# Stacking tile 0 by selection products on TensorE, from rows loaded once in natural order, with products on zeros between the first score products

## The chip, the cores and the metric

The kernel runs on all 8 cores of one Trainium2 chip. Each core takes 8 of the 64 batches and a full copy of the expert weights; the cores exchange nothing. The time of a run is the device time of the slowest core in microseconds. It is a little more than the longest span from first to last instruction, since something lies around the instructions. TensorE (PE), VectorE (DVE), ScalarE (ACT), GpSimd (POOL) and SyncE (SP, here only a queue that issues DMAs) run their own instruction streams and meet at semaphores.

## The reference, cut to what matters

```python
x = x + tanh(g_xattn) * attention(layernorm(x), ctx, ctx)      # 8 heads of 8 channels, softmax over 256 positions
x = x + tanh(g_ffn) * experts(layernorm(x))                    # 32 experts, the top 8 per token
# attention: q, k, v are (batch, 64 channels, 256); scores of a head are q^T k over its 8 channels
# experts:   silu(x Wg^T) * (x Wu^T) * routing weight, then Wd
```

`x` and `ctx_2048` are (64, 64, 256). The layer norm is over the last axis, so in natural order it is one mean and one deviation per partition. Only the queries are normalised; keys and values are the context as it comes.

## The kernel before

**Tiles and steps.** A core has 512 rows of 256 values, in 4 tiles of 128 rows. A tile holds 16 heads of 8 rows. A step takes 4 heads (its 4 jobs), so there are 16 steps, and steps 4t to 4t+3 belong to tile t. The attention loop runs `it` from -2 to 15. In pass `it` TensorE makes the scores of step it+2 (L864), moves the maxima of step it+1 into the query operand (`transpose_maxima`, L897 and L900), makes the transposed scores of step it (L876) and sums the values of step it-1 (L922). VectorE takes 4 maxima per pass (L645) out of a ring of 3 PSUM banks, ScalarE 4 exponentials (L523). `both_scores(it, 0)` and `both_scores(it, 1)` are the two halves of a pass, 2 jobs each.

**Stacks.** fp32r products lose low bits, so each operand is split into a high and a low part. The stacks `qs` and `ks` hold 4 partitions per channel: for a query high, low, high and a last slot for the maximum; for a key high, high, low and 1.0. One product over 32 partitions then gives a head's scores.

**Tile 0** is the special case, since nothing can start without it. The host ships it already stacked (`qk_stack`, three copies of each row, 128 KB for the queries and 128 KB for the keys of each of its 4 steps). SP loads six of the eight blocks, ScalarE's queue the keys of steps 0 and 1. Each step's block of queries then has its own moments (`moments(0)` to `moments(3)`, L620 and L623), its own deviation on GpSimd (`deviation`, L369 and L371), its normalisation (`normalise_stacked`), the low-part rounding on ScalarE (`part_of_keys`, `part_of_queries`, L490 and L494) and a subtraction on VectorE (L632, L636) or GpSimd (`stacked_keys`, `stacked_queries`).

**Tiles 1 to 3** are loaded in natural order (`tokens_in` L307, `keys_in` L310), normalised and split there, and stacked by 6 DMAs from SBUF to SBUF each (`stack_keys`, `stack_queries`). Their moments are taken by VectorE between the maxima of passes -2 to 0. For tile 1 ScalarE makes `xn` and `q_hi` (L507, L510) after GpSimd has worked out `minus` and `shift` (`offsets`), GpSimd the low parts.

**Order on SP's queue:** six blocks of tile 0, constants, rows and keys of tile 1, values, rows and keys of tile 2, values, router, gates, rows and keys of tile 3, rows of tile 0 (for the residual), then the six stacking DMAs of tile 1, which wait for their data one by one, then weights, values and the stacks of tiles 2 and 3 in turn.

**Products on zeros.** TensorE multiplies a zero tile 20 times at the start, 5 times after the first deviation and 3 times ahead of the first scores (`keep_awake`, `AWAKE`). `AWAKE[3]` is 0, so there are none in the loop.

**After the loop** come the expert products: 12 half units (L968), then 24 chunks of gate, up and down products (L968, L1008), in order on TensorE.

Of the kernel before, what the change touches and what calls it, by code (L numbers as in the profile page):

```python
# [44 lines left out]
COLUMNS = GROUPS + TILES - 1  # L45
# [3 lines left out]
AWAKE = (20, 5, 3, 0)  # L49
# [6 lines left out]
def flamingo_block(nc, qk_stack, k_stack, v_cols, x_rows, w_all, eye_marks, router, gates, out_rows):  # L56
    with ExitStack() as ctx:  # L57
# [17 lines left out]

        minus = sb("minus", [P, COLUMNS])
        shift = sb("shift", [P, COLUMNS])
        marks = sb("marks", [P, 2])
        vals = sb("vals", [P, TILES, KT, HEADS_TILE, VW])
        xin = sb("xin", [P, TILES, L])  # L80
        knat = sb("knat", [P, TILES - 1, L])

        stats = sb("stats", [P, COLUMNS, 6])
        mv = sb("mv", [P, COLUMNS, 2])
        rstd = sb("rstd", [P, COLUMNS])
        xn = sb("xn", [P, TILES - 1, L])
        q_hi = sb("q_hi", [P, TILES - 1, L], F32R)
        q_lo = sb("q_lo", [P, TILES - 1, L], F32R)  # L90
        k_hi = sb("k_hi", [P, TILES - 1, L], F32R)
        k_lo = sb("k_lo", [P, TILES - 1, L], F32R)

        part_q = sb("part_q", [P, GROUPS, L], F32R)
        part_k = sb("part_k", [P, GROUPS, L], F32R)
# [36 lines left out]
        raw = [x[:, n * TOKENS:(n + 1) * TOKENS].rearrange("p (m l) -> p m l", m=2) for x in (sl, su) for n in range(2)]  # L132
        xs = [hf[:, n * L:(n + 1) * L] for n in range(GROUPS)]

# [6 lines left out]
        st_ps = [bank[BANKS + i][:].rearrange("p (a q) -> p a q", a=KT) for i in range(BANKS)]  # L141
        mt_ps, rt_ps = bank[6][:, 0:L], bank[6][:, L:2 * L].rearrange("p (t h e) -> p t h e", t=TILES, h=2)
# [20 lines left out]
        qs_zero = [sem(f"qs_zero{t}") for t in range(1, TILES)]  # L163
# [10 lines left out]
        marks_in = sem("marks_in")  # L174
        raw_q_in = [sem(f"raw_q_in{n}") for n in range(GROUPS)]
        raw_k_in = [sem(f"raw_k_in{n}") for n in range(GROUPS)]
        xs_done = [sem(f"xs_done{n}") for n in range(GROUPS)]
        part_q_done = sem("part_q_done")
        part_k_done = sem("part_k_done")
        qs_done = [sem(f"qs_done{n}") for n in range(GROUPS)]  # L180
        ks_done = [sem(f"ks_done{n}") for n in range(GROUPS)]
        xn_done = [sem(f"xn_done{t}") for t in range(1, TILES)]
        q_hi_done = [sem(f"q_hi_done{t}") for t in range(1, TILES)]
        q_lo_done = sem("q_lo_done")
        k_hi_done = [sem(f"k_hi_done{t}") for t in range(1, TILES)]
        k_lo_done = sem("k_lo_done")
# [93 lines left out]
        DEVIATIONS = [(0, 1), (1, 2), (2, 4), (4, 5), (5, 7)]  # L280
        OFFSETS = [(2, 4), (4, 5)]
# [9 lines left out]
        def _(sp):  # L291
# [5 lines left out]
            def part_rows(part, t):  # L297
                return f32(part[:, t - 1, :])
# [10 lines left out]
            def keys_in(t):  # L309
                sp.dma_start(knat[:, t - 1], k_stack[t - 1, 0::SLOTS_D]).then_inc(k_in[t], 16)  # L310

            def stack_queries(t):
                sp.wait_ge(qs_zero[t - 1], 1)
                sp.wait_ge(q_hi_done[t - 1], 1)
                sp.dma_start(slot(qs, 0, t), part_rows(q_hi, t)).then_inc(q_stacked[t], 16)
                sp.dma_start(slot(qs, 2, t), part_rows(q_hi, t)).then_inc(q_stacked[t], 16)
                sp.wait_ge(q_lo_done, t)
                sp.dma_start(slot(qs, 1, t), part_rows(q_lo, t)).then_inc(q_stacked[t], 16)
# [815 lines left out]
```

## Time and profile before

| | |
|---|---|
| median of 3 runs | 180.7 us (179.76 to 181.14) |
| profiled execution, its own time | 181.28 us |
| its longest span (core 2) | 179.5 us |
| spans of the eight cores | 176.7 to 179.5 us |
| PE busy on core 2 | 165.0 us, 92% |
| DVE, ACT, POOL busy | 138.3, 99.8, 83.1 us |

The profiled execution took 1.8 us more than its longest span. The page is that of core 2. Busy time says which engine has little left; the chain of waits says which one sets the end; the timeline of a stretch says why. An L number is a line of the kernel. In a timeline a row is: start, duration, engine, line, operation, output<-input, shapes, count of merged instructions, and in brackets the idle time before it and who ended it. `SPq` and `ACTq` are queues that issue DMAs.

### The profile page before, as it was taken

What the parts mean: (1) busy time and instruction counts of PE and PEld (TensorE: products, weight loads), DVE (VectorE), ACT (ScalarE), POOL (GpSimd) and SP (SyncE); (2) the same over time, 40 slices, a digit from 0 to 9 for tenths busy, and PEclk for the clock granted to TensorE, in tenths of its full rate; (3) what the DMA queues carried; (4) which work ended last, traced back from release to release, by engine and by line L of the source; (5) the groups of instructions that cost most, each with busy time, mean ns of one, the idle gap of its engine ahead of it and who ended that gap; (6) DMA issues with size and microseconds to landing.
All of it is one profiled execution on the core that took longest, in us unless ns stands there. A gap on an engine that the chain in (4) does not pass through costs nothing. (4 is left out here: it accounts for less than half of the span.)

```text
span 179.5 us, 3596 instructions; the slowest of 8 cores (176.7 to 179.5 us)
## 1 busy us (share of the span) xinstructions
PE 165.0 (92%) x1304; PEld 133.8 (75%) x1304; DVE 138.3 (77%) x245; ACT 99.8 (56%) x197; POOL 83.1 (46%) x87
## 2 busy tenths in 40 slices
PE   7467999999899899899989999999999999999991
PEld 7345655655656666799978888888888888888891
DVE  5478959989899878477884688888888888874453
ACT  3427868988998887556446444444444444453210
POOL 5459999948709625010004444555555554440000
PEclk9955569999999999999999999999999999999999
DMA  4882379999420321100000422333200000000003
GB/s 118 190 252 77 117 163 286 381 375 393 171 88 4 94 84 36 53 4 2 0 0 4 148 93 67 109 105 94 88 4 0 0 0 2 5 0 0 0 0 117
DMA packets 10353, 16.71 MB, mean 93 GB/s; under 512 B 1504, under 2 KB 6880, under 8 KB 10336
## 3 DMA queue, kind: packets, MB, share of 16 engines
q1 hardware_dynamic: 9616, 15.97, 28.8%
q10 hardware_dynamic: 720, 0.53, 1.0%
q8 instruction: 10, 0.16, 0.4%
q14 instruction: 7, 0.06, 0.1%
HBM read 13.60 MB, written 0.52 MB: 79 GB/s over the span
## 5 line engine op out<-in xcount | busy, mean ns | idle before, releaser
L433 POOL TENSOR_TENSOR w_lo<-ws,w_hi 128x768 fp32r<-128x768 f32 x24 | 48.6, 2024 | 50.0 <-ACT w_hi L544 49.3
L645 DVE TENSOR_REDUCE mt<-bank 128x2 fp32r<-128x512 f32 x64 | 41.1, 682 | 5.9 <-PE bank L864 5.5
L968 PE MATMUL bank<-xh,w_hi 128*128 128x512 f32 (+1 forms) x120 | 42.6, 355 | 0.0
L968 PE MATMUL bank<-xl,w_hi 128*128 128x512 f32 (+1 forms) x120 | 41.9, 349 | 0.0
L968 PE MATMUL bank<-xh,w_lo 128*128 128x512 f32 (+1 forms) x120 | 41.7, 348 | 0.0
L768 DVE TENSOR_TENSOR hf<-su,wb 128x512 f32<-128x512 f32 (+1 forms) x30 | 38.8, 1296 | 0.1
L523 ACT ACTIVATE pr<-bank 128x512 f32<-128x512 f32 x64 | 35.1, 598 | 5.9 <-PE bank L876 5.4
L554 ACT ACTIVATE sl<-bank 128x512 f32<-128x512 f32 (+1 forms) x30 | 15.2, 511 | 40.5 <-PE bank L968 40.5
L760 DVE TENSOR_TENSOR su<-sl,bank 128x512 f32<-128x512 f32 (+1 forms) x30 | 17.3, 578 | 17.9 <-issue 9.1
L1008 PE MATMUL bank<-w_hi,ks 128*128 128x256 f32 x96 | 26.9, 281 | 0.7 <-DVE qs L752 0.7
L1008 PE MATMUL bank<-w_lo,ks 128*128 128x256 f32 x96 | 26.9, 280 | 0.0
L1008 PE MATMUL bank<-w_hi,qs 128*128 128x256 f32 x96 | 26.9, 280 | 0.0
L968 PEld LDWEIGHTS bank<-xh,w_lo 128*128 128x128 f32 x120 | 22.6, 188 | 3.2
L968 PEld LDWEIGHTS bank<-xh,w_hi 128*128 128x128 f32 x120 | 22.6, 188 | 2.8 <-issue 0.4
L968 PEld LDWEIGHTS bank<-xl,w_hi 128*128 128x128 f32 x120 | 22.6, 188 | 2.2
L864 PE MATMUL bank<-ks,qs 32*128 32x256 f32 x128 | 21.2, 379 | 2.9 <-DVE mt L645 2.5
L752 DVE TENSOR_TENSOR qs<-hf,ks 128x512 fp32r<-128x512 f32 (+1 forms) x30 | 20.3, 678 | 3.0 <-ACT ks L561 1.9
L561 ACT CAST ks<-hf 128x512 fp32r<-128x512 f32 (+1 forms) x30 | 15.9, 534 | 11.8 <-DVE hf L768 11.8
L876 PE MATMUL bank<-qm,ks 32*128 32x256 f32 x128 | 19.0, 362 | 1.4 <-ACT qm L516 1.0
L1008 PEld LDWEIGHTS bank<-w_hi,ks 128*128 128x128 f32 x96 | 18.1, 189 | 1.7 <-issue 0.9
L876 PEld LDWEIGHTS bank<-qm,ks 32*128 32x128 f32 x128 | 11.2, 201 | 10.5 <-issue 6.8
L922 PE MATMUL bank<-pr,vals 128*32 128x256 f32 x256 | 18.0, 401 | 0.9 <-DVE xl L684 0.9
(97 smaller groups left out, 217.6 us busy)
## 6 DMA issues: line engine op xcount, KB each, us to landing
ws<-in_w_all SPq DMA_DIRECT2D x24, 384.0 KB, 3.7
vals<-in_v_cols SPq DMA_DIRECT2D x3, 512.0 KB, 9.2
ks<-k_hi SPq DMA_DIRECT2D x6, 128.0 KB, 6.2
qs<-q_hi SPq DMA_DIRECT2D x6, 128.0 KB, 5.4
su<-in_qk_stack SPq DMA_DIRECT2D x4, 128.0 KB, 5.6
xin<-in_x_rows SPq DMA_DIRECT2D x4, 128.0 KB, 4.9
knat<-in_k_stack SPq DMA_DIRECT2D x3, 128.0 KB, 5.1
vals<-in_v_cols SPq DMA_DIRECT2D x1, 384.0 KB, 5.9
```

The costliest lines, as they stand in the source:

```text
L433: pool.tensor_tensor(w_lo[:, c % WEIGHT_RING, :], ws[:, c % STAGE_RING, :], f32(w_hi[:, c % WEIGHT_RING, :]), ALU.subtract).then_inc(w_lo_ ...
L523: act.activation(pr[:, s % SCORE_RING, TURNED[p]], st_ps[n % BANKS], ACT.Exp, scale=SCALE)\
L561: act.copy(hh[:, c % H_RING, tokens_of(n)], hf[:, place_of(n)]).then_inc(hh_done, 1)
L645: dve.tensor_reduce(mt2[:, s % SCORE_RING, :, row], s_ps[(JOBS * s + j) % BANKS], AX_X, ALU.max, negate=True).then_inc(max_done, 1)
L752: dve.tensor_tensor(hl[:, c % H_RING, tokens_of(n)], hf[:, place_of(n)], f32(hh[:, c % H_RING, tokens_of(n)]), ALU.subtract).then_inc(hl_d ...
L760: dve.tensor_tensor(su[:, place_of(n)], sl[:, place_of(n)], up_ps(n), ALU.mult).then_inc(su_done, 1)
L768: dve.tensor_tensor(hf[:, place_of(n)], su[:, place_of(n)], wb[:, tokens_of(n)], ALU.mult).then_inc(hf_done, 1)
L864: last = pe.matmul(s_ps[m % BANKS][:, a, :], qs[rows_of(j), s, a * P:(a + 1) * P], ks[rows_of(j), s, :], start=True, stop=True)
L876: last = pe.matmul(st_ps[n % BANKS][:, a, :], ks[rows_of(j), s, a * P:(a + 1) * P], qm[rows_of(j), s % SCORE_RING, :], start=True, stop=True)
L922: last = pe.matmul(pv_ps[QUAD * j:QUAD * (j + 1), :], vals[:, t, a, s % GROUPS * JOBS + j, :], pr[:, s % SCORE_RING, j, a, :], start=(a == ...
L968: last = pe.matmul(ps, w[:, r, col], x[:, k, tokens], start=(k == 0 and w is w_hi and x is xh), stop=(k == KT - 1 and w is w_lo))
L1008: last = pe.matmul(acc[t // 2][:, t % 2, :], h[:, c % H_RING, t * P:(t + 1) * P], w[:, r, DOWN:DOWN + L], start=(c == 0 and t % 2 == 0 and ...
```

## The change

Tile 0 is no longer loaded stacked. Its rows come once in natural order (`tokens_in(0)` is now SP's first DMA, and the late load of the same rows is gone), its keys once on ScalarE's queue (rows `0::4` of the host's stacked array). It gets one `moments`, one deviation, one normalisation and one split into high and low. TensorE then builds the stacks: for each of the 4 steps and for keys and queries, two products by selection matrices (`pick_hi`, `pick_lo`, zeros with ones placed from the identity) into PSUM, 16 products in all. VectorE copies the queries of steps 0 and 1 out, ScalarE those of 2 and 3 and all keys (adding 1.0 to the last slot by a bias). The slots' order changes (query high, high, low; key low, high, high).

Products on zeros: 18, then 4 after the key picks, 2 after the query picks, then 6 in each half of passes -2 and -1 and 3 in each half of passes 0 and 1, which is 36 in the loop.

The order on SP's queue changes too: `stack_keys(1)` and `stack_queries(1)` now stand ahead of `tokens_in(3)` and `keys_in(3)`. VectorE takes the moments of tile 1 after maximum 1 of pass -2, of tile 2 after maximum 1 of pass -1, of tile 3 after maximum 3 of pass -1.

```diff
-AWAKE = (20, 5, 3, 0)
+AWAKE = (18, 4, 2, 6, 3)
...
-        DEVIATIONS = [(0, 1), (1, 2), (2, 4), (4, 5), (5, 7)]
-        OFFSETS = [(2, 4), (4, 5)]
+        DEVIATIONS = [(0, 1), (1, 2), (2, 4)]
+        MOMENTS_AT = {(-2, 1): 1, (-1, 1): 2, (-1, 3): 3}
...
-            sp.dma_start(raw[0][:, 0, :], qk_stack[0, :, 0]).then_inc(raw_q_in[0], 16)
-            sp.dma_start(raw[1][:, 0, :], qk_stack[1, :, 0]).then_inc(raw_q_in[1], 16)
-            for n in range(2, GROUPS):
-                sp.dma_start(raw[n][:, 0, :], qk_stack[n, :, 0]).then_inc(raw_q_in[n], 16)
-                sp.dma_start(raw[n][:, 1, :], qk_stack[n, :, 1]).then_inc(raw_k_in[n], 16)
+            tokens_in(0)
             sp.dma_start(consts[:], eye_marks).then_inc(consts_in, 16)
             tokens_in(1)
             keys_in(1)
...
             sp.dma_start(g3[:], gates.partition_broadcast(P)).then_inc(gates_in, 16)
+            stack_keys(1)
+            stack_queries(1)
             tokens_in(3)
             keys_in(3)
-            tokens_in(0)
-            stack_keys(1)
-            stack_queries(1)
...
# GpSimd
             pool.memset(f32(nothing[:]), 0.0).then_inc(nothing_set, 1)
+            pool.memset(f32(pick_hi[:]), 0.0).then_inc(pick_zero, 1)
+            pool.memset(f32(pick_lo[:]), 0.0).then_inc(pick_zero, 1)
+            ones(1)
+            deviation(0, 1)
...
+            ones(2)
+            deviation(1, 2)
+            offsets(1)
             low_keys(1)
             low_queries(1)
             high_keys(2)
+            low_keys(2)
+            deviation(2, 4)
             normalise(2)
...
# ScalarE
+            act.dma_start(knat[:, 0], qk_stack[:, 0::SLOTS_D, 1].rearrange("g p l -> p g l")).then_inc(k_in[0], 16)
             act.wait_ge(half_set, 1)
             act.activation(warm[:], half[:], ACT.Exp)
+            place_low_ones()
+            high_keys(0)
+            high_queries(0)
+            for n in range(GROUPS):
+                picked_keys(n)
+                if n >= 2:
+                    picked_queries(n)
+            high_keys(1)
+            normalise(1)
+            high_queries(1)
...
# VectorE
+            def moments(t):
+                dve.wait_ge(rows_in[t], 16)
+                dve.bn_stats(stats[:, t, :], xin[:, t, :]).then_inc(stats_done, 1)
+                dve.wait_ge(stats_done, t + 1)
+                dve.bn_aggr(mv[:, t, :], stats[:, t, :]).then_inc(mv_done, 1)
...
             moments(0)
+            place_high_ones()
+            find_last_slot()
+            first_low_keys()
+            normalise_first()
+            first_low_queries()
+            picked_queries(0)
+            picked_queries(1)
...
                     if attends(it + 2):
                         maxima(it + 2, j)
-                    if j == 0 and it == FIRST:
-                        moments(3)
-                    if j == 1 and it - FIRST < TILES - 1:
-                        moments(GROUPS + it - FIRST)
+                    if (it, j) in MOMENTS_AT:
+                        moments(MOMENTS_AT[it, j])
...
# TensorE
+            def pick_keys(n):
+                pe.matmul(keys_ps[n], pick_hi[:, n, K_HIGH:K_HIGH + P], k_hi[:, 0, :], start=True, stop=False)
+                pe.matmul(keys_ps[n], pick_lo[:, n, K_LOW:K_LOW + P], k_lo[:, 0, :],
+                          start=False, stop=True).then_inc(keys_picked, 1)
+
+            def pick_queries(n):
+                if n >= 2:
+                    pe.wait_ge(ks_done, n - 1)
+                pe.matmul(queries_ps[n], pick_hi[:, n, Q_HIGH:Q_HIGH + P], q_hi[:, 0, :], start=True, stop=False)
+                pe.matmul(queries_ps[n], pick_lo[:, n, Q_LOW:Q_LOW + P], q_lo[:, 0, :],
+                          start=False, stop=True).then_inc(queries_picked, 1)
...
-            keep_awake(AWAKE[0])
-            pe.wait_ge(rstd_done, 1)
-            keep_awake(AWAKE[1])
-            pe.wait_ge(part_q_done, 1)
-            keep_awake(AWAKE[2])
+            keep_awake(AWAKE[0], 0)
+            pe.wait_ge(ones_placed[0], 1)
+            pe.wait_ge(ones_placed[1], 1)
+            pe.wait_ge(k_lo_done[0], 1)
+            for n in range(GROUPS):
+                pick_keys(n)
+            keep_awake(AWAKE[1], 0)
+            pe.wait_ge(q_lo_done[0], 1)
+            for n in range(GROUPS):
+                pick_queries(n)
+            keep_awake(AWAKE[2], 0)
             for it in range(FIRST, STEPS):
                 both_scores(it, 0)
-                if it < 0:
-                    keep_awake(AWAKE[3])
+                if it == FIRST:
+                    pe.wait_ge(qs_done[1], 1)
+                if it < 2:
+                    keep_awake(AWAKE[3 if it < 0 else 4])
...
                 both_scores(it, 1)
-                if it < 0:
-                    keep_awake(AWAKE[3])
+                if it < 2:
+                    keep_awake(AWAKE[3 if it < 0 else 4])
```

## Rows read from the trace of the kernel before

**Rows 1.** The page, core 2: busy time, and the chain that ended last by line.
```profile
PE 165.0 (92%) x1304; PEld 133.8 (75%) x1304; DVE 138.3 (77%) x245; ACT 99.8 (56%) x197; POOL 83.1 (46%) x87
...
PE bank L968 28%; PE bank L1008 19%; DVE y L841 1%; DVE qs L752 0%; DVE hf L768 0%; ACT ks L561 0%; DVEq L57 0%
```

**Rows 2.** Stretches of core 2: us, length, busy PE PEld DVE ACT POOL, clock, DMA, GB/s.
```profile
8.00:10.00 2.00, 1.19 (x6) 0.97 (x8) 0.75 (x2) 1.58 (x4) 0.73 (x1) 0.69 0.98 269
...
24.00:26.00 2.00, 2.00 (x19) 1.09 (x11) 0.69 (x2) 0.95 (x4) 2.00 (x3) 0.54 1.05 236
26.00:28.00 2.00, 2.00 (x34) 1.15 (x33) 2.00 (x4) 1.96 (x6) 2.00 (x3) 1.00 0.90 193
...
91.00:175.00 84.00, 83.41 (x499) 74.11 (x500) 64.08 (x69) 36.40 (x61) 33.89 (x16) 1.00 0.13 38
```

**Rows 3.** The view of all cores: span and mean granted clock of the shortest.
```profile
core 4: 176.7 us, clock 0.961
```

**Rows 4.** Timeline of TensorE, core 2: products on zeros, first scores, transposed maxima, a DMA wait.
```profile
1.25 5.05 PE L848 MATMUL bank<-nothing 128*128 128x256 f32 x25 [1.25 <-POOL nothing L438]
...
8.81 1.01 PE L848 MATMUL bank<-nothing 128*128 128x256 f32 x3 [2.51 <-ACT part_q L494]
...
9.75 0.79 PE L864 MATMUL bank<-ks,qs 32*128 32x256 f32 x5
...
21.15 0.80 PE L897 MATMUL bank<-ident,mt 128*128 128x256 f32 x2
...
22.82 1.93 PE L922 MATMUL bank<-pr,vals 128*32 128x256 f32 x16
...
25.41 0.68 PE L897 MATMUL bank<-ident,mt 128*128 128x256 f32 x2
...
28.74 0.49 PE L897 MATMUL bank<-ident,mt 128*128 128x256 f32 x2
...
30.47 1.07 PE L922 MATMUL bank<-pr,vals 128*32 128x256 f32 x16
...
38.05 0.38 PE L864 MATMUL bank<-ks,qs 32*128 32x256 f32 x2 [0.42 <-DMA qs<-q_lo]
```

**Rows 5.** The same on core 4: first scores, and maxima transposed in pass 3.
```profile
7.82 0.50 PE L864 MATMUL bank<-ks,qs 32*128 32x256 f32 x5
...
26.83 0.49 PE L897 MATMUL bank<-ident,mt 128*128 128x256 f32 x2
```

**Rows 6.** Timeline of VectorE, core 2: first two moments, the first maxima of step 2.
```profile
3.62 0.43 DVE L620 BATCH_NORM_STATS2 stats<-sl 128x6 f32<-128x256 f32 x1 [0.62 <-DMA sl<-in_qk_stack]
...
5.34 0.43 DVE L620 BATCH_NORM_STATS2 stats<-sl 128x6 f32<-128x256 f32 x1 [1.07 <-DMA sl<-in_qk_stack]
...
17.92 1.29 DVE L645 TENSOR_REDUCE mt<-bank 128x2 fp32r<-128x512 f32 x2 [0.57 <-PE bank L864]
19.13 0.42 DVE L620 BATCH_NORM_STATS2 stats<-xin 128x6 f32<-128x256 f32 x1
```

**Rows 7.** Timeline of GpSimd and ScalarE, core 4: from tile 1's deviation to `q_hi`.
```profile
11.67 0.22 POOL L369 TENSOR_SCALAR mv<-mv 128x1 f32<-128x1 f32 x1
...
12.95 0.19 POOL L380 TENSOR_TENSOR shift<-minus,rstd 128x1 f32<-128x1 f32 x1
...
13.70 0.58 ACT L507 ACTIVATE xn<-xin,shift,rstd 128x256 f32<-128x256 f32 x1
14.32 0.41 ACT L510 CAST q_hi<-xn 128x256 fp32r<-128x256 f32 x1
```

**Rows 8.** Timeline of SP's queue, core 2: the first DMA, and the stack of tile 1.
```profile
0.73 0.39 SPq L328 DMA_DIRECT2D sl<-in_qk_stack  x1
...
18.56 0.53 SPq L326 DMA_DIRECT2D ks<-k_lo  x1
19.19 0.55 SPq L315 DMA_DIRECT2D qs<-q_hi  x1
```

**Rows 9.** The page, DMA issues, core 2: KB each, us to landing.
```profile
xin<-in_x_rows SPq DMA_DIRECT2D x4, 128.0 KB, 4.9
```

More of the change, by code:

```diff
@@ L74, in flamingo_block @@
         nothing = sb("nothing", [P, L], F32R)
-        minus = sb("minus", [P, COLUMNS])
-        shift = sb("shift", [P, COLUMNS])
-        marks = sb("marks", [P, 2])
+        pick_hi = sb("pick_hi", [P, GROUPS, 1 + P], F32R)
+        pick_lo = sb("pick_lo", [P, GROUPS, 2 + P], F32R)
+        last_slot = sb("last_slot", [P, 1])
+        minus = sb("minus", [P, TILES])
+        shift = sb("shift", [P, TILES])
         vals = sb("vals", [P, TILES, KT, HEADS_TILE, VW])
         xin = sb("xin", [P, TILES, L])
[L81 to L95, printed above, removed]
+        knat = sb("knat", [P, TILES, L])
+        stats = sb("stats", [P, TILES, 6])
+        mv = sb("mv", [P, TILES, 2])
+        rstd = sb("rstd", [P, TILES])
+        xn = sb("xn", [P, TILES, L])
+        q_hi = sb("q_hi", [P, TILES, L], F32R)
+        q_lo = sb("q_lo", [P, TILES, L], F32R)
+        k_hi = sb("k_hi", [P, TILES, L], F32R)
+        k_lo = sb("k_lo", [P, TILES, L], F32R)
         qs = sb("qs", [P, STEPS, L], F32R)
@@ L501, in first_high_keys, with high_keys @@
[L501 to L510 removed]
+            def high_keys(t):
+                act.wait_ge(k_in[t], 16)
+                act.copy(k_hi[:, t, :], knat[:, t, :]).then_inc(k_hi_done[t], 1)
@@ new lines, in normalise, with high_queries, place_low_ones @@
+            def normalise(t):
+                act.wait_ge(shift_done, 1)
+                act.activation(xn[:, t, :], xin[:, t, :], ACT.Identity, scale=rstd[:, t:t + 1],
+                               bias=shift[:, t:t + 1]).then_inc(xn_done[t], 1)
+            def high_queries(t):
+                act.wait_ge(xn_done[t], 1)
+                act.copy(q_hi[:, t, :], xn[:, t, :]).then_inc(q_hi_done[t], 1)
+            def place_low_ones():
+                act.wait_ge(consts_in, 16)
+                act.wait_ge(pick_zero, 2)
+                act.copy(pick_lo[:, :, 2:].rearrange("k s (p i) -> k s p i", i=SLOTS_D)[:, :, :, 0],
+                         ident.rearrange("k (p s) -> k s p", s=GROUPS)).then_inc(ones_placed[1], 1)
@@ new lines, in normalise_first, with first_low_keys, first_low_queries @@
+            def normalise_first():
+                dve.wait_ge(rstd_done, 1)
+                dve.tensor_scalar(xn[:, 0, :], xin[:, 0, :], mv[:, 0, 0:1], rstd[:, 0:1],
+                                  ALU.subtract, ALU.mult).then_inc(xn_done[0], 1)
+            def first_low_keys():
+                dve.wait_ge(k_hi_done[0], 1)
+                dve.tensor_tensor(k_lo[:, 0, :], knat[:, 0, :], f32(k_hi[:, 0, :]), ALU.subtract).then_inc(k_lo_done[0], 1)
+            def first_low_queries():
+                dve.wait_ge(q_hi_done[0], 1)
+                dve.tensor_tensor(q_lo[:, 0, :], xn[:, 0, :], f32(q_hi[:, 0, :]), ALU.subtract).then_inc(q_lo_done[0], 1)
@@ L845, in _, with keep_awake @@
         def _(pe):
-            def keep_awake(products):
+            def keep_awake(products, into=7):
                 for i in range(products):
-                    pe.matmul(bank[7][:, 0:L], nothing[:, 0:P], nothing[:], start=True, stop=True)
+                    pe.matmul(bank[into][:, 0:L], nothing[:, 0:P], nothing[:], start=True, stop=True)
+            def pick_keys(n):
[8 more added lines that the diff above has]
+                          start=False, stop=True).then_inc(queries_picked, 1)
             def rows_of(j):
```

206 lines of the change are left out of this document (71 added, 135 removed).

## The prediction

> **What bounds the kernel now.** I read the page first. TensorE is busy 92% of the span, and the chain that ended last is nearly all the expert products of L968 and L1008 [rows 1]. The table of stretches shows that from 91 to 175 us TensorE is busy 83.4 of 84 us at a granted clock of 1.00 [rows 2]. The change touches nothing there. What is left to gain is when this block starts, and that is set by how early the attention loop gets going and how fast its first passes run. Two cores show that a shift at the start reaches the end. Core 2 has its first scores at 9.75 us, core 4 at 7.82; the transposed maxima of pass 3 follow at 28.74 and 26.83, 19.0 us later on both [rows 4, 5]. From there to the end of the span are 150.8 us on core 2 and 149.9 on core 4 (176.7 less 26.83) [rows 3 to 5]. Of the difference of 0.9, most is a wait of TensorE for a stacking DMA of tile 2 at 38.05, shown as 0.42 idle, which core 4 does not have [rows 4]. So three terms make the new end: the time of the first scores T0, the way from T0 to the transposed maxima of pass 3 (call it W, 19.0 now), and the rest.
>
> Last, the clock. After 25 products on zeros TensorE is idle 2.51 us, and in the stretch 8 to 10 the granted clock falls, to 0.50, the lower of its two levels (1.2 GHz); it is back at 1.00 (2.4 GHz) only in the stretch 26 to 28 [rows 2, 4]. The 16 sum products of a pass take 1.93 us at the lower and 1.07 at the upper level [rows 4].
>
> **T0.** Removed: the eight block loads of tile 0 with their moments, roundings and subtractions. Added: one chain. The rows of tile 0 are again the first DMA of SP, issued at 0.73; today's first block reaches VectorE at 3.62, so 2.9 us [rows 6, 8]. The second DMA is the constants; today's second one is used at 5.34 while the other blocks compete, and now fewer do, so I put the constants at 4.9, with 5.3 as the late end [rows 6]. Then come, one behind the other and each near 0.4 us (the 128x256 forms, 0.42 on VectorE and 0.41 on ScalarE [rows 6, 7]): placing ones, high keys, low keys, normalising, high queries, low queries. That is 2.5 us, 7.5 with small hand-overs. Deviation (0.6 + 0.6 us on GpSimd) fits beside it. The first query pick, its drain and VectorE's copy out of PSUM add about 1.0. T0 is 8.5 if TensorE is at its upper clock. The clearing of `pick_hi` and `pick_lo`, the 16 key and query picks and the copies of steps 1 to 3 lie beside this chain in that case. At the lower clock a zero product takes 0.20 us (25 in 5.05 [rows 4]); 8 key picks and 4 zeros ahead of the query picks then last 2.5 us instead of 1.4, and T0 is 9.8. Eighteen zeros end near 5.1 and leave an idle stretch of 1 us before the picks, so a core may meet them at either level, and the slowest of eight counts. I take 8.8: 0.95 better than 9.75.
>
> **W, up to step 2.** Here I find what the diff pays. VectorE must take the moments of tile 3 after the last maximum of step 1 (pass -1, job 3). Its rows are loaded by `tokens_in(3)`, which now stands on SP's queue behind the six stacking DMAs of tile 1, and these wait for their data. In time from T0: drain 0.5, two maxima of 0.6 and the moments of tile 1, 0.6, end at +2.4 [rows 6]. GpSimd's way from there to `shift` is 1.5 us (11.67 to 13.14), so +4.0; `xn` and `q_hi` on ScalarE take 0.58 and 0.41, so `q_hi` is there at +5.1 [rows 7]. SP meanwhile has issued the high keys; the low keys are issued at +4.8, then at a pitch of 0.63 us [rows 8] two of `q_hi` and one of `q_lo`, and the load of tile 3's rows follows at +7.35. It lands 2.9 us later if nothing competes [rows 6, 8], 4.9 if the queue is as full as it was for the loads of before [rows 9]. I take 2.9, since only four small transfers are under way. So the moments start at +10.25 and the maxima of step 2 at +10.9. Without this wait they could start at about +7.4. Now they start at 17.92, +8.2 [rows 6]. Before, `tokens_in(3)` was issued in the first 10 us and no maximum waited for it (the moments of 19.13 have no idle time before them [rows 6]). The Trainium skill, DMA: Bandwidth & Descriptors, "Rules for kernel authors", says to issue a DMA early and to wait late. The trace of before agrees, by those moments of 19.13 us without a wait; the change breaks the rule, and by it the loss is the whole of what is computed here. The same page ("Anatomy of one DMA") fits one transfer as about 2.0 us plus its bytes over 436 GB/s, an estimate of 2.3 us for 128 KB, by which the sum would be 0.6 lower; the rows have 2.9, and I go by them.
>
> Queued behind the waiting moments on VectorE are all maxima of step 2. TensorE is in order: it makes the scores of jobs 0 to 2 of step 2, then needs a free bank for job 3, which only the first maximum of step 2 gives. I put it there at +7.7 and idle until +11.5, with ScalarE's last two exponentials of step 0 stuck behind it. That is 3.8 us of idle, longer than the 2.51 after which the clock fell before. The products on zeros (24 in passes -2 and -1, some 2.4 us at half of 0.20 each) keep TensorE dense before this hole and can't fill it, since they stand in program order. So I expect the lower clock from about there.
>
> **W, from step 2 on.** From +11.5: half a microsecond of products, 3 zeros at 0.2, the half pass of step 1's transposed scores, bound by maxima at 0.6 each, and 3 zeros: transposed maxima of pass 1 at +14.0, where it is 21.15 - 9.75 = +11.4 now [rows 4]. Pass 1 took 4.26 (21.15 to 25.41) at the lower clock; with 3 zeros more on the path it is 4.9, and less if the clock rises in it. TensorE is then busy without a break, as it was from about 18.5 to 25.5 before. I allow 0.8 for an earlier rise: +18.1. Pass 2 was 3.33 (25.41 to 28.74); the same gives W = 21.5. It is 2.5 us more than 19.0.
>
> **The rest.** SP starts the weight loads about at +8.6, 17.4 us, where it was 21 on core 2. GpSimd's work for tile 2 waits for the same moments as before. Stacks of tile 2 therefore come earlier against a loop that is later, and the wait at 38.05 goes; I count the 0.75 of it that core 4 lacks (150.8 less 149.9, rounded down). If the queue is as slow as now, this gain is 0. The extra 12 zeros of passes 0 and 1 are counted above; 16 picks and the constants cost nothing else.
>
> **Sum.** -0.95 + 2.5 - 0.75 = +0.8 us on the profiled execution's 181.28, which stands 0.6 above the median of the runs. On the median: 180.7 + 0.8 = **181.5 us**, no change that a measurement can tell; about 1% (178.9 to 182.5) is what it can tell.
>
> **Rivals.**
> *Slower (0.27).* The clock stays low through passes 1 and 2, and the key picks are at the lower level. T0 is 9.8 (+1.0), pass 1 keeps its 0.8, and pass 2 at the lower clock costs 5.0 and not 3.3, since the sums alone are 0.9 longer (1.93 for 1.07). Part overlaps with ScalarE, so I count +2.6 on top of the forecast: 184.1, and 183.3 if one of the two holds. For it: the return of the clock was late before, 26 us, and eight cores draw for the worst. Against it: TensorE is denser here. It decides where the clock is not back 4 us after TensorE resumes.
> *The zeros do their work (0.13).* The clock stays at its upper level across the hole or comes back at once. Then pass 1 starts at +13.5 and passes 1 and 2 take 3.0 and 3.3: W = 19.8, with T0 8.5: -1.25 + 0.8 - 0.75 = -1.2, 179.5. Against it stands the fall after 2.51 us.
> *No hole (0.12).* The load of tile 3's rows is in time, because a step of my chain from T0 is shorter than it looks. Maxima then go on at +7.4, transposed maxima of pass 1 at +10, passes of 3.1: W = 16.1, -0.95 - 2.9, the DMA wait kept: 176.9. For it only: ScalarE is freed of 4 operations per step. Against it: each link of the chain has a row.
> *The forecast (0.48)*, with a range of its own of 180.3 to 182.6.
>
> **Numbers.** Range 178.9 to 183.9: it leaves out the case without a hole and the worst corner. Faster by over 1%: 0.12 and 0.03 of the case of zeros, 0.15. Slower: 0.25 of its rival and 0.05 of the forecast, 0.30. Within 1%: 0.55.
>
> **What would show it.** T0: the first scores row near 8.8, and spread less over the cores. The hole: a row of moments on VectorE waiting some 3 us for the DMA of `xin`, and a gap of about 3.8 us on TensorE around 16.5 to 20. The clock: 0.50 in the stretches behind it. W: transposed maxima of pass 3 near 30. No wait for `q_lo` in pass 6. It is wrong if the moments of tile 3 don't wait, or if the clock stays at 1.00 through the hole.

## The result, and the profile after

The changed kernel takes 192.2 us (median of 4 runs, 191.25 to 194.1) against 180.66 (179.76 to 181.14): the ratio is 1.066, with a 95% interval of 1.061 to 1.071. That is 11.5 us slower, where the forecast was no change. Some runs fall into a slower state, in which the cores of one die run at a lower clock and the whole takes longer; ratios and their intervals below leave such runs out. The profiled execution took 191.95 us; its spans are 183.8 to 189.8 us, and the page is again that of core 2.

From the page of the changed kernel (busy time of each engine; then the granted clock of TensorE in 40 slices of the span; then the chain that ended last, by line):
```profile
span 189.8 us, 3673 instructions; the slowest of 8 cores (183.8 to 189.8 us)
...
PE 171.9 (91%) x1352; PEld 140.1 (74%) x1352; DVE 138.7 (73%) x242; ACT 98.3 (52%) x196; POOL 78.3 (41%) x77
...
PEclk9879756956999999999999999999999999999999
...
PE bank L966 26%; PE bank L1006 18%; DVE y L824 1%; DVE qs L736 0%; DVE hf L752 0%; ACT ks L537 0%; DVEq L59 0%
```
The end is set as before, by the expert products [rows 1]. What differs is when they can start. One slice is 4.7 us, and the clock row shows two dips behind the start, in slices 5 to 7 and in slices 9 and 10.

Timeline of TensorE on core 2, changed kernel: key picks, query picks, first scores, the last product ahead of the hole, then the transposed maxima (L895) of passes 1 and 3 and what follows them.
```profile
7.50 0.35 PE L834 MATMUL bank<-k_hi,pick_hi 128*128 128x256 f32 x1 [2.34 <-DVE k_lo L603]
...
9.72 0.41 PE L841 MATMUL bank<-q_hi,pick_hi 128*128 128x256 f32 x1
...
11.79 0.38 PE L859 MATMUL bank<-ks,qs 32*128 32x256 f32 x2
...
19.15 0.38 PE L859 MATMUL bank<-ks,qs 32*128 32x256 f32 x1
25.90 0.58 PE L859 MATMUL bank<-ks,qs 32*128 32x256 f32 x1 [6.37 <-DVE mt L630]
...
29.09 0.63 PE L895 MATMUL bank<-ident,mt 128*128 128x256 f32 x2
...
36.47 0.48 PE L895 MATMUL bank<-ident,mt 128*128 128x256 f32 x2
...
38.71 0.55 PE L859 MATMUL bank<-ks,qs 32*128 32x256 f32 x1 [1.33 <-DVE mt L630]
...
39.40 1.93 PE L920 MATMUL bank<-pr,vals 128*32 128x256 f32 x16
```
Set beside [rows 4], core 2 against core 2, the 10.3 us of span (189.8 less 179.5) divide like this:

| stretch | before | after | difference | forecast |
|---|---|---|---|---|
| start to the first scores, T0 | 9.75 | 11.79 | +2.0 | -0.95 |
| T0 to the transposed maxima of pass 1 | 11.4 | 17.3 | +5.9 | +2.6 |
| pass 1 to pass 3 | 7.6 | 7.4 | -0.2 | -0.1 |
| pass 3 to the end of the span | 150.8 | 153.3 | +2.6 | -0.75 |

Three of the four stretches lose time. The causes are taken one by one below: the hole, a second idle time, and the late start (experiments 6 and 7).

**The hole.** Timeline of SP's queue, then of VectorE, both core 2 of the changed kernel:
```profile
18.33 0.60 SPq L316 DMA_DIRECT2D qs<-q_lo  x1
18.97 1.87 SPq L305 DMA_DIRECT2D xin<-in_x_rows  x1
```
```profile
5.95 0.43 DVE L592 BATCH_NORM_STATS2 stats<-xin 128x6 f32<-128x256 f32 x1 [2.95 <-DMA xin<-in_x_rows]
...
17.00 1.29 DVE L630 TENSOR_REDUCE mt<-bank 128x2 fp32r<-128x512 f32 x2
24.61 0.43 DVE L592 BATCH_NORM_STATS2 stats<-xin 128x6 f32<-128x256 f32 x1 [6.32 <-DMA xin<-in_x_rows]
```
The load of tile 3's rows stands behind the last stacking DMA of tile 1. It is issued at 18.97 and used at 24.61, 5.6 us later. VectorE waits 6.3 us for it, TensorE 6.4 us behind VectorE. All eight cores show this wait, 4.0 to 6.3 us.

Stretches of core 2, changed kernel: us, length, busy PE PEld DVE ACT POOL with counts, granted clock, DMA share, GB/s.
```profile
18.00:20.00 2.00, 1.53 (x17) 1.07 (x13) 0.29 (x1) 1.35 (x3) 0.73 (x1) 1.00 0.63 204
20.00:22.00 2.00, 0.00 (x0) 0.00 (x0) 0.00 (x0) 0.00 (x0) 0.00 (x0) 0.93 0.05 10
22.00:24.00 2.00, 0.00 (x0) 0.00 (x0) 0.00 (x0) 0.00 (x0) 0.00 (x0) 0.50 0.44 92
...
30.00:32.00 2.00, 2.00 (x19) 1.32 (x23) 1.24 (x2) 1.52 (x4) 1.92 (x4) 0.51 1.02 390
32.00:34.00 2.00, 2.00 (x30) 1.21 (x22) 0.74 (x3) 1.13 (x3) 1.85 (x3) 1.00 1.03 378
...
38.00:40.00 2.00, 1.29 (x13) 0.83 (x17) 1.97 (x6) 0.70 (x2) 2.00 (x2) 0.70 1.08 370
```
From 20 to 24 us no engine does anything at all. The clock falls to 0.50 in this gap and is back at 1.00 only from 32 us on. The gap is not full of transfers either: they run at 10 GB/s from 20 to 22 us and at 92 from 22 to 24, where the loop later moves 370 to 390.

**The second idle time.** After 38 us the clock is down again, as the last row shows. The timeline of VectorE and then that of GpSimd, same core, show where it comes from:
```profile
35.76 1.43 DVE L724 CAST r_hl<-router_sb 128x64 fp32r<-128x64 f32 x1
37.23 0.76 DVE L726 TENSOR_TENSOR r_hl<-router_sb,r_hl 128x64 fp32r<-128x64 f32 x1
```
```profile
35.31 1.83 POOL L412 TENSOR_TENSOR w_lo<-ws,w_hi 128x768 fp32r<-128x768 f32 x1
37.07 0.84 POOL L408 CAST w_hi<-ws 128x768 fp32r<-128x768 f32 x1
```
Splitting the router's 64 columns takes VectorE 2.2 us, where the same two pieces took 0.75 and 0.34 on core 2 of the kernel before. Each piece ends just when a GpSimd instruction ends: the cast at 37.19 with GpSimd's at 37.14, the subtraction at 37.99 with GpSimd's at 37.91. The maxima wait behind them. TensorE is idle for 1.33 us, its clock falls, and the 16 sum products take 1.93 us in place of 1.07. No run takes this wait alone out of the changed kernel; experiment 9 does it in a faster version.

### The profile page after: what moved, and what is told of

The parts are those of the page before. It is cut to its first block and busy times, and to the rows that moved or that the text cites. A ratio compares the mean times of both kernels' runs of the same rounds, so it can differ in the third digit from the quotient of the medians.

```text
span 189.8 us, 3673 instructions; the slowest of 8 cores (183.8 to 189.8 us)
## 1 busy us (share of the span) xinstructions
PE 171.9 (91%) x1352; PEld 140.1 (74%) x1352; DVE 138.7 (73%) x242; ACT 98.3 (52%) x196; POOL 78.3 (41%) x77
## 5 line engine op out<-in xcount | busy, mean ns | idle before, releaser
L744 DVE TENSOR_TENSOR su<-sl,bank 128x512 f32<-128x512 f32 (+1 forms) x30 | 17.2, 578 | 17.9 <-issue 9.1
L859 PE MATMUL bank<-ks,qs 32*128 32x256 f32 x128 | 20.3, 361 | 8.3 <-DVE mt L630 8.3
L537 ACT CAST ks<-hf 128x512 fp32r<-128x512 f32 (+1 forms) x30 | 15.9, 534 | 11.8 <-DVE hf L752 11.8
L920 PE MATMUL bank<-pr,vals 128*32 128x256 f32 x256 | 19.0, 419 | 0.9 <-DVE xl L668 0.9
L859 PEld LDWEIGHTS bank<-ks,qs 32*128 32x128 f32 x128 | 12.2, 203 | 9.8 <-DVE mt L630 9.1
```

What stands on the lines that cost most here:

```text
L537: act.copy(hh[:, c % H_RING, tokens_of(n)], hf[:, place_of(n)]).then_inc(hh_done, 1)
L744: dve.tensor_tensor(su[:, place_of(n)], sl[:, place_of(n)], up_ps(n), ALU.mult).then_inc(su_done, 1)
L859: last = pe.matmul(s_ps[m % BANKS][:, a, :], qs[rows_of(j), s, a * P:(a + 1) * P], ks[rows_of(j), s, :], start=True, stop=True)
L920: last = pe.matmul(pv_ps[QUAD * j:QUAD * (j + 1), :], vals[:, t, a, s % GROUPS * JOBS + j, :], pr[:, s % SCORE_RING, j, a, :], start=(a == ...
```

## The experiments

Milestones below are the first scores and the transposed maxima of passes 1 and 3, as in the table. W is the way from T0 to those of pass 3: 19.0 before, 24.7 after.

**1. The order of the loads.** Edit of the changed kernel:
```diff
+            tokens_in(3)
+            keys_in(3)
             stack_keys(1)
             stack_queries(1)
-            tokens_in(3)
-            keys_in(3)
```


> The changed kernel with one edit: the loads of tile 3's rows and keys stand ahead of the six stacking DMAs of tile 1 on SP's queue again, as they did before the change. Theory A (the hole: VectorE waits 6.3 us for the rows of tile 3 in pass -1, TensorE is idle 6.4 us and the clock falls): the wait of the tile 3 moments is gone, transposed maxima of pass 1 follow the first scores by about 10.5 us and not 17.3, the clock stays at 1.00, and the time falls by 8 to 11 us, to 182 to 184. Rival B (the late first scores, 11.8 us and not 9.75, and the zeros cost the time, the hole is only where the delay shows): the time falls by less than 4 us. The first scores stay near 11.8 on core 2 under both.

Measured: 183.4 us, 1.013 of before (1.006 to 1.021), so 8.8 us less than the changed kernel. One of its four runs took 196.5 us; the median of the other three is 183.2, so differences from 183.4 below are uncertain by 0.2. Core 2, first scores and transposed maxima of passes 1 and 3:
```profile
12.31 0.50 PE L859 MATMUL bank<-ks,qs 32*128 32x256 f32 x4
...
22.15 0.40 PE L895 MATMUL bank<-ident,mt 128*128 128x256 f32 x2
...
28.32 0.48 PE L895 MATMUL bank<-ident,mt 128*128 128x256 f32 x2
```
No VectorE wait for `xin` is left past the start, W is 16.0, and that core's clock stays at 1.00 from 12 to 38 us. The first scores are no earlier than in the changed kernel. The hole is the order of two lines on a queue, and it costs most of the loss.

**2. The other end of the same wait.** The moments of tile 3 are taken two passes later, the load stays late:
```diff
-        MOMENTS_AT = {(-2, 1): 1, (-1, 1): 2, (-1, 3): 3}
+        MOMENTS_AT = {(-2, 1): 1, (-1, 1): 2, (1, 3): 3}
```


> The changed kernel with one edit: the moments of tile 3 are taken after maximum 3 of pass 1 and no longer after maximum 3 of pass -1; the load stays late on SP's queue. It frees VectorE of the wait without touching the DMA order. Theory A: VectorE no longer waits in pass -1, the maxima of step 2 start near 18 us, the time falls by 5 us or more; part may come back as a wait at the new place, since the load lands at 24.5 on core 2, and GpSimd's work for tile 2 waits for the same moments. Rival B: it stays within 2 us of the changed kernel's 192.2.

Measured: 184.8 us, 1.022 (1.016 to 1.029), 7.4 us less than the changed kernel. So it is the pair that costs, a load late on one queue and its first reader early on VectorE; either half mended brings most of it back. VectorE on core 1:
```profile
29.37 0.43 DVE L592 BATCH_NORM_STATS2 stats<-xin 128x6 f32<-128x256 f32 x1 [3.79 <-DMA xin<-in_x_rows]
```
It still waited 3.8 us for the rows, two passes later, and core 5 waited 2.5. On these two cores the load took 8.6 and 7.4 us from issue to use, longer than in any other kernel here.

**3. The order alone, in the kernel before.** `tokens_in(3)` and `keys_in(3)` are moved behind `stack_queries(1)` and nothing else:
```diff
-            tokens_in(3)
-            keys_in(3)
             tokens_in(0)
             stack_keys(1)
             stack_queries(1)
+            tokens_in(3)
+            keys_in(3)
```


> The kernel before the change with one edit alone: the loads of tile 3's rows and keys go behind the six stacking DMAs of tile 1 on SP's queue. Its moments of tile 3 stay where they were, after maximum 1 of pass 0. Theory A (the order makes the hole in any kernel): VectorE waits there for the load until about 26 us, TensorE is idle some 5 us, the time is 4 to 8 us longer, 185 to 189. Rival: the later place of the moments hides the load, within 1.5 us of 180.7.

Measured: 186.8 us, 1.035 (1.026 to 1.044): +6.1 us from this move alone. VectorE on core 1, kernel before with this move:
```profile
26.24 0.43 DVE L620 BATCH_NORM_STATS2 stats<-xin 128x6 f32<-128x256 f32 x1 [7.00 <-DMA xin<-in_x_rows]
```
The same row had no idle time in [rows 6]. The load was issued at 21.03 here, so it took 5.2 us. The reader stands where it stood before, so a load moved back is enough to make the hole.

**4. The products on zeros in the loop.** Taken out with the hole in place, and taken out with the order mended:
```diff
-AWAKE = (18, 4, 2, 6, 3)
+AWAKE = (18, 4, 2, 0, 0)
```


> The changed kernel without the 36 products on zeros in the loop (6 per half in passes -2 and -1, 3 per half in passes 0 and 1 set to 0). If the zeros only lengthen TensorE's path: 1 to 2 us faster than the changed kernel, since 12 of them lie behind the hole at the lower clock. If they keep the clock up before the hole and that matters: passes -2 and -1 run at the lower clock, and the time is the same or up to 1.5 us longer. The hole stays in both.

> Both edits: the loads of tile 3 ahead of the stacking DMAs, and no products on zeros in the loop. Against the kernel with the order alone it prices the zeros where there is no hole. If the zeros hold the clock: it shows 0.50 from about 12 to 25 us as the kernel before the change does, and is 1 to 3 us slower than the order alone. If the score products hold the clock by themselves, or the clock doesn't matter since VectorE sets the pace: within 0.7 us of it or faster.

Measured: with the hole 190.5 us, 1.053 (1.046 to 1.059), 1.7 less than with zeros; one of its four runs took 193.0, the median of the other three is 190.1. With the order mended 186.5 us, 1.032 (1.025 to 1.039), 3.1 more than with zeros. So the zeros are worth 3.1 us once the loop has no hole, and show no gain while it has one. Granted clock of core 2 without zeros, order mended:
```profile
14.00:16.00 2.00, 1.25 (x7) 0.97 (x6) 2.00 (x5) 0.33 (x1) 1.60 (x5) 0.73 0.25 84
16.00:18.00 2.00, 1.82 (x13) 1.06 (x12) 1.83 (x5) 0.95 (x3) 1.45 (x4) 0.50 0.19 65
...
32.00:34.00 2.00, 1.91 (x17) 0.58 (x16) 1.81 (x4) 1.08 (x2) 2.00 (x2) 0.50 1.08 399
```
and the same core with zeros, order mended:
```profile
14.00:16.00 2.00, 2.00 (x16) 1.51 (x13) 1.97 (x6) 0.00 (x0) 1.05 (x3) 1.00 0.39 131
16.00:18.00 2.00, 2.00 (x17) 1.74 (x17) 1.97 (x5) 1.28 (x3) 1.47 (x3) 1.00 0.00 0
```
Over the eight cores W is 17.3 to 19.6 without zeros and 16.0 to 16.3 with them. The 1.7 of the first pair isn't all zeros: the late load took 2.6 to 4.1 us from issue to use on the eight cores there, and 3.3 to 5.6 in the changed kernel.

**5. Zeros alone, in the kernel before.** `AWAKE = (20, 5, 3, 6, 3)` and the condition `it < 2` at its two places in the loop.

> The kernel before the change with the 36 products on zeros alone (6 per half in passes -2 and -1, 3 per half in passes 0 and 1). If zeros hold the clock here as they do in the changed kernel with the order restored: granted clock 1.00 from the first scores on, passes 0 to 2 together 1.5 to 3 us shorter, 178 to 179.5. If they only lengthen TensorE's path, or the clock has fallen already before the first scores: 180 to 182.

Neither branch came. The four runs took 183.2, 183.4, 187.7 and 189.9 us, too far apart for a ratio, and even the two best are slower than all seven runs of the kernel before beside them (179.2 to 182.4). In the trace cores 1, 2 and 7 have their maxima of pass 3 early, at 25.0 to 25.3 us, with W 17.2 to 17.3; core 5 has them at 31.0, with W 22.3 and a granted clock of 0.50 from 10 to 26 us. There the zeros only cost: from T0 to the first transposed maxima it needs 6.3 us and not 4.6. Core 3 then waits 3.4 us for a stacking DMA of tile 2, cores 2 and 4 wait 1.4 and 1.2: a faster loop runs into the stacks.

**6. How the rows lie in memory.** On top of experiment 1, the host lays the rows and keys of tile 0 in the order of their partitions, so that each of the two first loads reads its rows in order, one 1 KB row every 2 KB, as the block loads of the kernel before did. The permuting loads step 4 KB (rows) and 8 KB (keys) and jump between the four groups, so order and spacing change together:
```diff
-                sp.dma_start(xin[:, t], by_row(x_rows[:, t])).then_inc(rows_in[t], 16)
+                rows = by_row(x_rows[:, t]) if t else first_rows[:, 0]
+                sp.dma_start(xin[:, t], rows).then_inc(rows_in[t], 16)
...
-            act.dma_start(knat[:, 0], qk_stack[:, 0::SLOTS_D, 1].rearrange("g p l -> p g l")).then_inc(k_in[0], 16)
+            act.dma_start(knat[:, 0], first_rows[:, 1]).then_inc(k_in[0], 16)
```


> The kernel with the order restored (the one that measured 183.4), with one edit: the host lays rows and keys of tile 0 out in the order of the partitions, so both loads read one 1 KB row per partition in order, as the block loads before the change did. Theory P (the order of rows in the DRAM side makes these two loads slow: 4 to 6 us where a block took 2.9): the rows reach VectorE at 3.6 to 3.9 on all cores, first scores up to 1 us earlier, the time 0.3 to 1 us lower; the constants, which land at 5.8 to 6.4, then set the first scores. Rival Q (the loads are slow because eight cores load at once, whatever the order): no change in landing, within 0.5 us.

Measured: 178.1 us, 0.985 of before (0.978 to 0.993), 5.4 us less than experiment 1, where at most 1 was expected. T0 is 8.1 to 9.0 on the eight cores, where experiment 1 had 9.3 to 12.5. That is 3.5 us on the slowest core; core 7, which ended last in experiment 1, also waited 1.95 us there for a stacking DMA of tile 2 and then lost the clock, and no core waits for a stack for over 0.5 us here. The timeline of all engines on core 4, in experiment 1:
```profile
0.73 0.69 SPq L305 DMA_DIRECT2D xin<-in_x_rows  x1
1.47 0.83 SPq L327 DMA_DIRECT2D consts<-in_eye_marks  x1
...
4.19 0.43 DVE L592 BATCH_NORM_STATS2 stats<-xin 128x6 f32<-128x256 f32 x1 [1.19 <-DMA xin<-in_x_rows]
...
6.29 0.43 ACT L474 CAST pick_lo<-consts 128x128 fp32r<-128x128 f32 x1 [3.36 <-DMA consts<-in_eye_marks]
...
7.63 0.36 PE L834 MATMUL bank<-k_hi,pick_hi 128*128 128x256 f32 x1 [2.17 <-DVE k_lo L603]
...
9.30 0.42 PE L841 MATMUL bank<-q_hi,pick_hi 128*128 128x256 f32 x1
...
11.57 0.79 PE L859 MATMUL bank<-ks,qs 32*128 32x256 f32 x4
```
The same core with the rows in order:
```profile
0.73 0.39 SPq L306 DMA_DIRECT2D xin<-in_first_rows  x1
1.18 0.42 SPq L328 DMA_DIRECT2D consts<-in_eye_marks  x1
...
3.59 0.43 DVE L593 BATCH_NORM_STATS2 stats<-xin 128x6 f32<-128x256 f32 x1 [0.59 <-DMA xin<-in_first_rows]
...
3.94 0.45 ACT L475 CAST pick_lo<-consts 128x128 fp32r<-128x128 f32 x1 [1.26 <-DMA consts<-in_eye_marks]
...
5.28 0.36 PE L835 MATMUL bank<-k_hi,pick_hi 128*128 128x256 f32 x1
...
7.14 0.39 PE L842 MATMUL bank<-q_hi,pick_hi 128*128 128x256 f32 x1 [0.21 <-DVE q_lo L608]
...
8.52 0.50 PE L860 MATMUL bank<-ks,qs 32*128 32x256 f32 x4
```
The rows come 0.6 us earlier here, and the constants, whose own DMA is unchanged, 2.35 earlier: 6.29 against 3.94. The permuting load takes longer to issue (0.69 for 0.39), and the DMA of the constants behind it is late as well: issued 0.29 us later, it needs 4.8 us until it is used and not 2.8. The load of the keys on ScalarE's queue changed in the same edit, so which of the two delays the constants is open. The picks start 2.35 us earlier, with no idle time ahead of them, and the clock holds: it is 1.00 from 3 to 9 us, where experiment 1 has 0.50 from 9 to 12. The eight query picks and two zeros take 1.4 us (7.14 to 8.52) and not 2.3 (9.30 to 11.57).

**7. The same rows with the hole kept.** The edit of experiment 6 on the changed kernel itself.

> The changed kernel, its late load of tile 3 kept, with the rows and keys of tile 0 laid out in the order of the partitions. It prices the layout where the hole is: first scores at 8.1 to 9.0 us and not 9.7 to 11.8. If the hole moves along with the first scores (every link of the chain starts from them): 3 to 5 us faster than 192.2, 187 to 189. If the late load lands no earlier for its own reason: within 1.5 us of 192.2. The forecast before the change would have been right on the first scores with this layout, and the difference to 181.5 that is left is the hole's.

Measured: 187.6 us, 1.036 (1.030 to 1.041), 4.6 less than the changed kernel. T0 is 8.2 to 8.9 on all cores, but VectorE still waits 4.0 to 7.8 us for tile 3. With experiment 6 this gives the ladder: stacking by products with plain loads and an early load of tile 3 is 2.6 us faster than before (178.1); the hole adds 9.6 (187.6), the permuting loads 4.6 more (192.2). Taken in the other order, by experiment 1, the permuting loads come to 5.4 and the hole to 8.8.

**8. More zeros at the start.** `AWAKE[0]` from 18 to 28, on top of experiment 6.

> The same, and 28 instead of 18 products on zeros at the start, so TensorE is busy until about 7 us and not 5. Theory C (the picks run at the lower clock, 0.21 us a product, since TensorE is idle for up to 2 us before them; that is the part of the late first scores that DMA doesn't explain): the 16 picks take 0.12 us each on most cores, first scores 1 to 1.5 us earlier than without, the time 1 to 1.5 us lower. Rival: the extra zeros end after the low keys are ready and push the picks back, or the clock rises no sooner: within 0.5 us or slower.

Measured: 178.7 us, 0.989 (0.981 to 0.997). No gain over 178.1; T0 is 8.8 to 9.8, later than without, as the rival had it. After experiment 6 there is no idle time ahead of the picks that more zeros could fill.

**9. The router's split off VectorE.** On top of experiment 6, GpSimd splits the router after `low_queries(1)`, in its own order, and ScalarE makes the gate product:
```diff
# VectorE
-                if it == 2:
-                    gates_and_router()
# GpSimd
             low_queries(1)
+            router_parts()
             high_keys(2)
# ScalarE
+                act.wait_ge(th_done, 1)
+                act.activation(gx[:], th[:, 0:1], ACT.Identity, scale=g3[:, 2:3]).then_inc(gx_done, 1)
```


> The kernel with the order restored and the rows of tile 0 in the order of the partitions (178.1), with one edit: the router's split (two operations) goes from VectorE in pass 2 to GpSimd after tile 1's low queries, and the gate product to ScalarE. Theory G (VectorE's operations on two SBUF operands wait for GpSimd's running instruction; the router split and the gate product then take 0.7 to 0.8 us each instead of 0.15 to 0.3, TensorE waits for a maximum and the clock falls a second time on some cores): no such wait in pass 2, pass 3 takes 3.3 us on all cores and not 3.3 to 4.8, the time 0.5 to 1.5 us lower. Rival (that slack is given back at the wait for tile 2's stack in pass 6): within 0.4 us.

What it was to remove is seen best on core 0 of experiment 6, first its timeline of TensorE, then a stretch of 1 us:
```profile
26.65 0.38 PE L860 MATMUL bank<-ks,qs 32*128 32x256 f32 x1 [0.77 <-DVE mt L631]
```
```profile
28.00:29.00 1.00, 1.00 (x12) 0.22 (x4) 0.89 (x2) 0.17 (x1) 0.92 (x2) 0.50 1.01 371
```
The same two on core 2, where the wait is as long and at the same time:
```profile
26.65 0.38 PE L860 MATMUL bank<-ks,qs 32*128 32x256 f32 x1 [0.76 <-DVE mt L631]
```
```profile
28.00:29.00 1.00, 0.90 (x17) 0.46 (x9) 1.00 (x3) 0.77 (x3) 0.92 (x2) 1.00 1.05 385
```
On core 0 the clock fell behind the wait, on core 2 it did not. On core 0 the pass from the maxima of pass 3 to those of pass 4 took 4.8 us (24.98 to 29.80), on cores 2 and 6, with the wait and the clock held, 4.0, and on the other five 3.3. With the router on GpSimd it takes 2.7 on all eight cores. The time, however, is 178.3 us, 0.987 (0.983 to 0.991): nothing gained. TensorE on core 0 of this kernel shows what took it back:
```profile
34.45 0.39 PE L859 MATMUL bank<-ks,qs 32*128 32x256 f32 x2 [1.57 <-DMA qs<-q_lo]
```
The loop now arrives before the stacks of tile 2 and waits for them on four cores: 1.6 us on core 0, 2.2 on core 2, 1.5 on core 4, 0.9 on core 6. The clock falls once more on cores 0 and 4; on core 2, which waits longest, it stays at 1.00.

**10. Stacks earlier on the queue.** On top of experiment 6, the stacks of tile t+1 follow the values of tile t, ahead of the next weights:
```diff
-                if t >= 2:
-                    stack_keys(t)
-                    stack_queries(t)
+                if t + 1 < TILES:
+                    stack_keys(t + 1)
+                    stack_queries(t + 1)
```


> The same base, with another single edit: SP issues the stacking DMAs of tile t+1 right after the values of tile t, ahead of weight chunks 2 and 3 and the values of tile 2. Theory S (in pass 6 some cores wait for tile 2's low queries, since those DMAs stand behind 1.3 MB of weights and values): the waits for the stack are gone and its landing is 2 us or more earlier; 0.3 to 1 us lower. Rival: SP now waits for the low queries with the weight loads behind it, GpSimd's weight splits come later, and the expert products or pass 9 pay: slower by up to 2 us.

> Both edits together, against the same kernel before. If both theories hold and add up: 176.5 to 177.2, faster than every other kernel of this study. If the loop's steady pace (VectorE near full) takes the gain back: the same as the better of the two.

Measured: 177.6 us alone, 0.983 (0.979 to 0.986), 0.5 under experiment 6, whose runs it overlaps. With experiment 9, 176.4 us (176.17 to 176.99), 0.976 (0.973 to 0.980). From the page of the kernel with both:
```profile
span 174.1 us, 3673 instructions; the slowest of 8 cores (173.7 to 174.1 us)
...
PEclk9999999999999999999999999999999999999999
```
Neither wait is left (on core 2 TensorE's longest single one behind the start is 0.5 us in the attention loop and 0.7 in the expert products), no core loses the clock, and the eight spans lie within 0.4 us of each other, where they were 6 us apart in the changed kernel. Each edit alone left the other's wait standing (with the stacks early, three cores still wait 0.76 us beside the router's split); the two together are the fastest version, 4.2 us under the kernel before.

## Why the prediction was wrong

The forecast was +0.8 us; core 2 has +10.3 in its span. The 9.5 that are missing are 3.0 of T0, 3.3 of the way to pass 1 and 3.3 of the rest, each rounded.

- **The step that failed is the landing time of the 128 KB load of rows, put at 2.9 us in two terms of the sum and measured at 5.2 and 5.6 on core 2. In T0 (8.8 forecast, 11.8 measured) it turned even the sign.** I priced the new first load by the row of a plain block, 2.9 us [rows 6, 8]. The new load permutes rows, and its own form stood in [rows 9] at 4.9 us; I read that figure as a full queue. On core 2 it took 5.2 (0.73 to 5.95). Nor did I see that the constants behind it suffer too: 6.17, where I had 4.9 and 5.3 as the late end. Experiments 6 and 7 give 5.4 and 4.6 us for the form of the two first loads together. With plain loads T0 was 8.1 to 9.0, as forecast, but partly by luck: on core 4 the constants were used at 3.94, a microsecond before my 4.9, and from there to the first scores it took 4.6 us where I had 3.6. Nor did T0 spread less over the cores: 9.7 to 11.8 in the changed kernel, 7.8 to 9.75 for cores 4 and 2 before.
- A smaller miss in the same step: I let the first scores follow the first query pick, 1.0 us. TensorE's program has all eight query picks and two zeros ahead of them, 2.1 us on core 2 (9.72 to 11.79) at the lower clock. Of the 3.3 us between my 8.5 and 11.8 there, 1.3 is the late constants, 0.9 the way from them to the first query pick and 1.1 this one. TensorE had been idle for 2.34 us ahead of the key picks (its row at 7.50), and in experiment 6, without that idle time, the clock stays up: so the late load costs more than its own delay.
- **The hole: place and mechanism right, its size not.** The load was forecast at T0+7.35 and issued at +7.2; TensorE's idle time was to begin at +7.7 and did (last row before the gap 19.15, 0.38 long). The term that was mis-sized is the landing, again 2.9 for 5.6. The rows stood at +12.8, not +10.25, TensorE was idle 6.4 us and not 3.8, and restarting at the lower clock took 3.2 us to pass 1 and not 2.5. On the kernels with this order the cores that waited range from 2.6 to 5.9 us from issue to use, in experiment 2 up to 8.6, and the slowest core sets the time. I should have taken the late end for it.
- The rule that the prediction named from the Trainium skill (DMA: Bandwidth & Descriptors, "Rules for kernel authors": issue a DMA early, wait late) spoke against the change, and experiments 1 and 3 price breaking it at 8.8 and 6.1 us here. The mistake was not in the rule but in the price I put on it. The fit that the prediction names beside it, from "Anatomy of one DMA", is one for transfers that GpSimd issues, and its 2.3 us in both terms would have made the sum 1.2 us lower, not 0.6; the rows went the other way.
- **Passes 1 and 2: right.** 4.1 and 3.3 us, forecast 4.1 and 3.3. The clock fell in the hole and came back at 32 us, about as said.
- **The rest (-0.75 forecast, +2.6 measured).** The wait for `q_lo` in pass 6 did go. What I had not read at all is the router's split on VectorE: 0.75 and 0.34 us before, 1.43 and 0.76 in the changed kernel, where pass 3 comes 7.7 us later and beside GpSimd's weight splits. The pass behind it took 5.5 us on core 2 and 3.4 before, 2.1 of the 2.6. In spans without that second fall the cores end at 183.8 to 185.9 us; cores 2 and 6, which have it, at 189.8 and 188.8.
- **The rivals.** The slower one (184.1) had the lower clock in it, but kept the 2.9. The case without a hole said W = 16.1; where the hole was removed W was 16.0 on core 2 of experiment 1 and on all cores of experiment 6. The number is right, the reason only in part: I gave the work that ScalarE loses and nothing else, while experiment 4 shows that without the zeros W is 17.3 to 19.6. Its 176.9 us rested on the same T0; the kernel that comes nearest took 178.1, with two waits left in it, the router's and that for the stack of tile 2. With both gone it is 176.4.
- **The range** ended at 183.9. Its centre had 2.9 us in two terms that share one error, and I had varied them as if one could be wrong without the other. With 4.9, the nearest row of the right form, in both terms, the sum would be 4 us higher, 185.5, still short but on the right side.

## What to carry to other kernels

Price a DMA by a row of its own access pattern, not by its bytes, and when the trace has two figures for it ask which of them has the form you will issue. When a load moves back on a queue, look for its first reader and for what stands behind that reader on its in-order engine: here that cost 6.1 us with the reader where it was and 8.8 with the reader moved forward too, more than all that the change wins. Removing a wait in a tightly balanced loop only moves the loop to the next late transfer, so mend both and measure them together before giving up either.

## What the hardware showed that I had not expected

- **How rows lie in memory costs time, also for the DMA behind.** Two 128 KB loads of the same bytes: 2.5 to 3.1 us from issue to use in plain order (experiment 6, eight cores), 3.3 to 5.8 when the source rows are permuted (experiment 1). On core 4 the next DMA on the queue was itself longer to issue, 0.83 us for 0.42. The permuted rows also lie 4 KB apart and not 2, and no run separates the order from the spacing.
- **One late load issued slowly.** In the changed kernel the issue of tile 3's rows took 1.4 to 1.95 us on six cores and 0.6 on two. In experiment 3 it took 0.6 on all eight, and the load still needed up to 5.9 us. At 20 to 22 us hardly a byte moved. Form and place alone don't make the slow issue: without the zeros (experiment 4, hole kept) the same load at the same place took 0.6 on all eight cores to issue, and 2.6 to 4.1 to use. What it waited for is open, and so is what part the permuted form has in the landing.
- **A small instruction on VectorE can last as long as GpSimd's.** The 64-column cast took 0.18 us on core 0 of experiment 6 and 1.43 in the changed kernel. The Trainium skill, SBUF — State Buffer, "Who interferes with whom", says that the port pair shared by the two engines is an exclusive lock, held for a whole instruction. The ends at 37.19 and 37.99 beside GpSimd's 37.14 and 37.91 agree with that, and so does core 0 of experiment 6: there the gate product, one element per partition, took 0.78 us, ending at 26.00 beside GpSimd's 25.98, and 0.14 on core 2 of the changed kernel. The pass got 0.6 to 2.1 us shorter when the split moved to GpSimd's own order.
- **A short idle time can cost the clock, and does not always.** After 0.77 us without work the granted clock went from 1.00 to 0.50 on core 0 of experiment 6, and the pass took 4.8 us, where five other cores took 3.3. On cores 2 and 6 waits of 0.76 and 0.75 us at the same place left it at 1.00; in experiment 9 it fell behind 1.57 us on core 0 and held behind 2.22 us on core 2. So the length of the idle time alone doesn't decide it, and what does is open here. The prediction had only the fall after 2.51 us [rows 4]. The Trainium skill, TensorE: Matmul & The Clock Gate, "A second HAM failure mode: psum-queue depth-cycling", says that frequent small idles between groups of products can make the clock swing between its two levels; the fall on core 0 agrees, the cores on which it held show that one such idle need not do it.
